# GpSimd in place of ScalarE for the second places of the high parts of Q and K

## Chip, cores and metric

The kernel runs on the 8 cores of one Trainium2 chip. Each core takes two of the 16 channels and runs the same program; no core speaks to another. The metric is the device time in microseconds of the slowest core. Several runs are made of a kernel and the median is quoted.

## What is computed

A state-space (S4D) kernel gives a 256 x 512 tensor for each of 16 channels. It goes through one transformer layer: layer norm, attention of 16 heads of 32 with rotary embedding on half of each head, residual and layer norm, then a gated feed-forward with ternary weights and 8-bit activations, residual and layer norm.

```
h = S4D(...)                                  # (16 channels, 256 tokens, 512)
Q, K, V = split(layernorm(h)*ln_w + ln_b @ W_in)
Q, K = rope(Q), rope(K)
ctx = softmax(Q K^T / sqrt(32)) V
h = layernorm(h + h + ctx @ W_out)
h = layernorm(h + ffn(h))                     # silu(bit(h,w1)) * bit(h,w2) -> bit(.,w3)
```

## The kernel before

The program is written engine by engine, in three phases: the S4D kernel, attention, and the feed-forward. Semaphores alone order the engines; each engine runs its own instructions in the order in which they are written. The tensors of one core are two channels of 256 tokens, taken as two tiles (t = 0 and 1) of 128 tokens.

For exactness, Q and K are used as sums of two fp16 numbers, a high and a low part. The tiles `qs` and `ks` hold three places of 32 columns for every head: Q as (high, low, high) and K as (high, high, low), so that one product over 96 rows gives high*high + low*high + high*low. For a tile of 128 tokens the places are filled by three kinds of instructions, each once for `qs` and once for `ks`:

- `high` (line 1338, copies on line 1342): ScalarE rounds the fp32 Q or K in `qk` to fp16 in the first place, and counts semaphore `a_hi`.
- `high_again` (line 1344, copies on line 1347): ScalarE rounds the same fp32 once more into the second place, and counts `a_dup`.
- `low_parts` (line 1057, line 1060): VectorE or GpSimd writes fp32 minus high as the low part, and counts `a_lo`.

TensorE then transposes a tile in four groups of eight heads (`stacks`, line 1157; matmuls of line 1174). The first group of a tile waits for both counters:

```
if i % 4 == 0:
    pe.wait_ge(a_lo[t], 2 * (c + 2))
    pe.wait_ge(a_dup, 4 * (c + 1) + 2 * t + 2)
```

ScalarE copies each transposed group out of PSUM into `QT` or `KT` (`stack_out`, line 1349, copies on line 1359), except the last one, which VectorE copies (`last_stack_out`, line 1468). A group past the first two waits for a copy-out that frees its bank (`a_tout`).

The attention phase begins with an opening, which makes Q, K, V of channel 0 and the normalised input of channel 1. Then come passes c = 0, 1, 2. Pass 0 computes the scores, the exponentials (`exps`, line 1386) and the context of channel 0, and beside them Q, K and their tables for channel 1. In the code these bear c = 0, in the opening c = -1; the change touches those of c = -1 (tile 1 only) and of c = 0 (both tiles).

The order on each engine around the change:

- ScalarE, opening: `high`, `high_again` of tile 0, a `squash` of weights (line 188), two `stack_out`, `high`, `high_again` of tile 1, five more `stack_out`, and two `projection.high` (line 393) of channel 1's input.
- GpSimd, opening: `low_parts` of tile 0, then scalar work on one column for the weights' scale (`arctanh.start`, line 1848, and one `halve` of eleven small instructions, lines 1853 to 1865), then two `first_norm.inverse_deviation` (line 1764), which give the inverse deviations of channel 1's two tiles. Pass 0 goes on with two more halvings, a series, and the rotation (lines 1051 to 1055) of channel 1's tile 0.
- VectorE, opening: `low_parts` of tile 1, `values_out` (line 1463), `first_norm.statistics` (line 1754), `last_stack_out`, then `first_norm.normalise` (lines 1769 and 1771) of both tiles, which waits for `inverse_deviation`; then `values_out` and two `projection.low` (line 398).
- TensorE, opening: the `stacks` and the product for V (lines 351 to 354), then the transposes of channel 1's normalised input (line 387). Pass 0 then starts with eight score products (line 1237) and the first projection for channel 1, which waits for `projection.low`.

In pass 0 ScalarE runs, in this order: two squashes, `high` of tile 0, `exps(0)`, `high_again` of tile 0, `exps(1)`, `high` of tile 1, `exps(2)`, `high_again` of tile 1, `ctx_high(0)` (line 1391), a squash, `exps(3)`, `ctx_high(1)`, a squash, four `stack_out`. GpSimd runs the rotation, `low_parts` of tile 0, the sums of exponentials `sum_keys` (line 1109), `context_low(0)` (line 1103), `low_parts` of tile 1, `context_low(1)`, `context_low(2)`, and then the scalar work for the second and third weights.

Of the kernel before, what the change touches and what calls it, by code (L numbers as in the profile page):

```python
# [952 lines left out]
def attention_phase(nc, ctx, block, ps, X, mats, io, attn, weights, front, first_norm, norm, projection, ring_full, ring_free):  # L953
# [22 lines left out]
    qs, ks = (sb(n, [P, 2, HEADS, 3, DH], F16) for n in ("qs", "ks"))  # L976
# [19 lines left out]
    a_hi, a_dup = sem("a_hi"), sem("a_dup")  # L996
# [65 lines left out]

    SUMMED = (1, 2)

    def direct(c, g):

        return c == B - 1 or g not in SUMMED
# [19 lines left out]
    @block.gpsimd  # L1087
    def _(pool):
        norm.constants(pool)
        pool.memset(front.half[:], -0.5).then_inc(a_set, 1)  # L1090
        front.arctanh.constants(pool)
        pool.wait_ge(a_set, 1)

        low_parts(pool, -1, 0)
        front.arctanh.start(pool, slice(0, 1))
        front.arctanh.halve(pool, slice(0, 1))
        for t in range(TT):
            first_norm.inverse_deviation(pool, 1, t)

        def it(c, cur, nxt, nn, prev):  # L1100
            def context_low(g):
                pool.wait_ge(a_chi, 4 * c + g + 1)
                pool.tensor_tensor(CT_lo[:, g, :], cf[:, g % 2, :], CT_hi[:, g, :], ALU.subtract).then_inc(a_clo, 1)  # L1103

            def sum_keys(g):

                for y in (2 * g, 2 * g + 1):
                    pool.wait_ge(a_exp, 8 * c + y + 1)
                    pool.tensor_tensor(psum_ring[y % 4], PT[:, y % 4, :, 0, :], PT[:, y % 4, :, 1, :], ALU.add).then_inc(a_sum, 1)  # L1109

            first, second, third = (slice(w, w + 1) for w in range(3))
            if c == 0:
                for _ in range(Arctanh.HALVINGS - 1):
                    front.arctanh.halve(pool, first)
                front.arctanh.series(pool, first)
            if nxt:
                pool.wait_ge(a_rope[1], 4 * (c + 1))
                rotate(pool, Ring(c, cur, nxt, nn, prev), 0, a_rope[0], c + 1)
                low_parts(pool, c, 0)
            if c == 1:  # L1120
                for _ in range(Arctanh.HALVINGS - 1):
                    front.arctanh.halve(pool, second)
                front.arctanh.series(pool, second)
            if prev and cur:
                norm.inverse_deviation(pool, c - 1)
            if c == 1:
                front.arctanh.start(pool, third)
                for _ in range(Arctanh.HALVINGS):
                    front.arctanh.halve(pool, third)
                front.power(pool, 0)  # L1130
                front.power(pool, 1)
            if cur and not direct(c, 1):
                sum_keys(1)
                sum_keys(2)
            if cur:
                context_low(0)
            if nn:
                for t in range(TT):
                    first_norm.inverse_deviation(pool, c + 2, t)
            if nxt:  # L1140
                low_parts(pool, c, 1)
            if cur:
                context_low(1)
            if cur:
                context_low(2)
            if c == 0:
                front.arctanh.start(pool, second)
                front.arctanh.halve(pool, second)
            if cur:
                context_low(3)  # L1150
            if c == 1:
                front.arctanh.series(pool, third)
        run(pool, it)

    @block.tensor
# [181 lines left out]
    def _(act):  # L1337
# [30 lines left out]
        for i in range(2):  # L1368
            stack_out(-1, opening, i)
        high(-1, 1)  # L1370
        high_again(-1, 1)
        for i in range(2, 7):
            stack_out(-1, opening, i)
        for t in range(TT):
# [2 lines left out]
        def it(c, cur, nxt, nn, prev):  # L1377
            r = Ring(c, cur, nxt, nn, prev)

            def exps(g):  # L1380
                for pr in range(2):
                    y = 2 * g + pr
                    act.wait_ge(a_st, 8 * c + y + 1)
                    if y >= 4 or prev:
                        act.wait_ge(a_pv, 4 * c + y // 2 - 1)
                    act.activation(PT[:, y % 4].rearrange("p h k q -> p h (k q)"), ps[:, PAIRS[pr], :], ACT.Exp,  # L1386
                                   scale=SCALE).then_inc(a_exp, 1)

            def ctx_high(g):
                act.wait_ge(a_ctx, 4 * c + g + 1)  # L1390
                act.copy(CT_hi[:, g, :], cf[:, g % 2, :]).then_inc(a_chi, 1)  # L1391

            if c == 0:
                for i in range(weights.QUARTERS):
                    weights.sum_abs(act, 1, i)
                weights.squash(act, 1, 0)
                weights.squash(act, 1, 1)
            if c == 1:
                weights.squash(act, 2, 0)
                weights.squash(act, 2, 1)  # L1400
                weights.squash(act, 2, 2)
            if nxt:
                high(c, 0)
            if cur:
                exps(0)
            if nxt:
                high_again(c, 0)
            if cur:
                exps(1)
            if nxt:  # L1410
                high(c, 1)
            if c == 1:

                for t in range(TT):
                    act.wait_ge(norm.out, t + 1)
                    front.sum_squares(act, 0, t, t)
            if cur:
                exps(2)
            if nxt:
                high_again(c, 1)  # L1420
            if cur:
                ctx_high(0)
            if c == 0:
                weights.squash(act, 1, 2)
            if cur:
                exps(3)
                ctx_high(1)
            if c == 1:
                front.quantise(act, 0)
            if c == 0:  # L1430
                weights.squash(act, 1, 3)
            if nxt:
                for i in range(4):
                    stack_out(c, r, i)
            if cur:
                ctx_high(2)
            if c == 1:
                front.inputs_out(act, 0, 0, 3)
            if nxt:
                stack_out(c, r, 4)  # L1440
                stack_out(c, r, 5)
            if cur:
                ctx_high(3)
            if c == 1:

                act.activation(front.set_in[:], front.set_in[:], ACT.Silu).then_inc(front.K["f_table"], 1)
                front.quantise(act, 1, (0,))
            if nxt:
                stack_out(c, r, 6)
                for i in range(weights.QUARTERS):  # L1450
                    weights.sum_abs(act, 2, i)
            if nn:
                for t in range(TT):
                    projection.high(act, r.of("X", t), t)
# [811 lines left out]
```

## Time and profile before

| | us |
|---|---|
| median of 3 runs | 261.32 (260.77 to 262.5) |
| the profiled execution, its time | 262.09 |
| its span on the slowest core (core 0), first to last instruction | 260.2 |
| spans of the other cores | 256.7 to 259.2 |
| busy on core 0: VectorE, ScalarE, TensorE, GpSimd | 213.0, 184.0, 183.7, 177.2 |

All rows are of core 0, in microseconds from the start of its span. ACT is ScalarE, DVE is VectorE, POOL is GpSimd, PE is TensorE. In a timeline a row is: start, length, engine, line, operation, output and inputs, shape, count, and in brackets the idle time before it with what ended it.

### The profile page before, as it was taken

Reading aid. Unit: us, or ns where it says so; the run is one execution under the profiler, and the core shown is the slowest. Engines: PE = TensorE matmul, PEld = TensorE weight load, DVE = VectorE, ACT = ScalarE, POOL = GpSimd, SP = SyncE. Lnnn points to the kernel's source line nnn. Section 1 sums busy time; section 2 is a strip of 40 time slices with the busy share of each in tenths; the row PEclk is TensorE's granted clock in tenths of the full one; section 3 lists DMA queues with packets and bytes.
Section 4 is the critical chain, followed back from the end, with each engine's and each line's share of the span. In section 5 each row is a group of like instructions: output and inputs, shape, how many; then the busy total and the mean of one; then the engine's idle time right before and its main releaser. Section 6 shows DMA issues by size and latency. Waiting matters only on the chain.

```text
span 260.2 us, 5393 instructions; the slowest of 8 cores (256.7 to 260.2 us)
## 1 busy us (share of the span) xinstructions
PE 183.7 (71%) x2078; PEld 99.3 (38%) x2078; DVE 213.0 (82%) x369; ACT 184.0 (71%) x261; POOL 177.2 (68%) x271
## 2 busy tenths in 40 slices
PE   0199337387064898899788977459959797979781
PEld 0034107254044445465344544224434243434340
DVE  3899996996796689888869894999499978898973
ACT  2896776568964539975889897458554799787630
POOL 2698998899997108877568577788747767763500
PEclk9999955767955599999979999956999989999998
DMA  6998352522395299800002957200000000010011
GB/s 123 292 342 284 130 193 78 107 59 83 101 188 199 81 301 320 288 6 0 0 3 39 304 168 266 115 3 0 3 0 0 4 0 0 0 44 0 0 68 54
DMA packets 8665, 27.61 MB, mean 106 GB/s; under 512 B 1712, under 2 KB 1712, under 8 KB 7472
## 3 DMA queue, kind: packets, MB, share of 16 engines
q1 hardware_dynamic: 8640, 27.27, 33.9%
q8 instruction: 16, 0.26, 0.4%
q14 instruction: 9, 0.07, 0.1%
HBM read 23.86 MB, written 1.05 MB: 96 GB/s over the span
## 4 chain that ended last, share of the span: by engine, by line
POOL 32%; PE 18%; DVE 16%; issue 16%; ACT 12%; DMA 3%; SPq 1%; POOLq 0%; DVEq 0%; ACTq 0%
PE ps L2005 3%; DMA attn_ln<-L_attn_ln_b 3%; PE ps L351 2%; PE ps L641 2%; PE ps L352 2%; ACT slot L188 2%; PE ps L354 2%; POOL CT_lo L1103 2%; PE ps L609 2%; POOL PT L1959 1%; POOL arctanh L1862 1%; DVE cf L1510 1%; POOL w_chunk L1109 1%; POOL arctanh L1856 1%; POOL arctanh L1863 1%
## 5 line engine op out<-in xcount | busy, mean ns | idle before, releaser
L2016 PE MATMUL ps<-w,wi_hi 128*128 128x512 f16 x128 | 30.9, 395 | 1.9 <-DVE PT L2138 0.9
L188 ACT ACTIVATE slot<-slot,w_inv 128x2048 f32<-128x2048 f32 x12 | 23.6, 1996 | 10.0 <-DVE w_inv L183 9.4
L641 PE MATMUL ps<-w 128*32 128x32 f32 x512 | 14.3, 234 | 20.8 <-DVE w L905 13.3
L1959 POOL TENSOR_TENSOR PT<-PT,wi_hi 128x512 f32<-128x512 f32 x15 | 19.2, 1292 | 9.7 <-ACT QT L2036 5.2
L641 PEld LDWEIGHTS ps<-w 128*32 128x32 f32 x512 | 13.0, 146 | 25.1 <-DVE w L905 15.1
L2016 PEld LDWEIGHTS ps<-w,wi_hi 128*128 128x128 f16 x128 | 12.5, 101 | 18.5 <-DVE PT L2138 2.6
L351 PE MATMUL ps<-wi_hi,xT_hi 128*128 128x512 f16 x48 | 19.2, 400 | 0.1
L352 PE MATMUL ps<-wi_lo,xT_hi 128*128 128x512 f16 x48 | 19.2, 400 | 0.0
L1386 ACT ACTIVATE PT<-ps 128x1024 f32<-128x1024 f32 x16 | 15.5, 1022 | 5.1 <-PE ps L1296 5.1
L1499 DVE TENSOR_REDUCE mneg<-ps 128x4 f16<-128x1024 f32 x16 | 18.8, 1213 | 0.2 <-PE ps L1237 0.2
L263 PE MATMUL ps<-slot,lnb_b 128*128 128x512 f32 x24 | 13.3, 722 | 6.4 <-DMA slot<-L_attn_W_in 6.4
L1510 DVE RECIPROCAL cf<-ps 128x256 f32<-128x256 f32 x8 | 14.0, 1752 | 3.1 <-PE ps L1280 3.0
L2055 ACT ACTIVATE KT<-ps,f_d 128x512 f32<-128x512 f32 x16 | 10.7, 677 | 5.5 <-PE ps L2016 5.5
L799 POOL TENSOR_TENSOR w<-ga,f_re 128x768 f32<-128x768 f32 x8 | 13.9, 1742 | 0.8 <-DVE ga L531 0.7
L1296 PE MATMUL ps<-QT,KT 112*128 112x256 f16 x64 | 10.5, 315 | 4.6 <-DVE QT L1532 3.4
L609 PE MATMUL ps<-ga,mats 128*128 128x512 f32 x8 | 7.4, 1027 | 7.8 <-DVE ga L531 5.5
L354 PE MATMUL ps<-wi_hi,xT_lo 128*128 128x512 f16 x48 | 12.6, 386 | 0.0
L1103 POOL TENSOR_TENSOR CT_lo<-cf,CT_hi 128x256 f16<-128x256 f32 x8 | 7.3, 915 | 7.8 <-ACT CT_hi L1391 7.7
L2138 DVE TENSOR_TENSOR PT<-ps,KT 128x512 f32<-128x512 f32 x16 | 10.9, 684 | 1.5 <-ACT KT L2055 0.8
L1237 PE MATMUL ps<-KT,QT 96*128 96x256 f16 x64 | 9.1, 281 | 4.2 <-DVE mneg L1499 3.7
L195 DVE TENSOR_SCALAR w<-slot 128x2048 f16<-128x2048 f32 x8 | 12.0, 1504 | 0.0
L1060 POOL TENSOR_TENSOR qs<-qk,qs 128x512 f16<-128x512 f32 x3 | 3.7, 1222 | 11.9 <-ACT qs L1342 11.9
(305 smaller groups left out, 633.6 us busy)
## 6 DMA issues: line engine op xcount, KB each, us to landing
slot<-L_ffn_w SPq DMA_DIRECT2D x12, 1024.0 KB, 8.9
w_chunk<-L_ffn_w SPq DMA_DIRECT2D x8, 512.0 KB, 4.7
slot<-L_attn_W_in SPq DMA_DIRECT2D x4, 768.0 KB, 12.2
f_re<-w SPq DMA_DIRECT2D x4, 288.0 KB, 2.9
f_im<-w SPq DMA_DIRECT2D x4, 288.0 KB, 3.5
slot<-L_attn_W_out SPq DMA_DIRECT2D x1, 1024.0 KB, 17.5
wi_hi<-L_ffn_g SPq DMA_DIRECT2D x1, 1024.0 KB, 11.2
out<-X SPq DMA_DIRECT2D x4, 256.0 KB, 2.0
```

The source lines that it names most:

```text
L188: act.activation(self.piece(i), self.piece(i), ACT.Tanh, scale=self.inv[:, w:w + 1]).then_inc(self.squashed, 1)
L263: ins = pe.matmul(self.ps[:, 2 + n, :], self.lnb_b[:, k, :], self.wi[:, k, n * D:(n + 1) * D], start=(k == 0), stop=(k == KD - 1))
L351: pe.matmul(out, ah(k), bh(k), start=(k == 0), stop=False)
L352: pe.matmul(out, ah(k), bl(k), start=False, stop=False)
L354: ins = pe.matmul(out, al(k), bh(k), start=False, stop=(k == KD - 1))
L641: ins = pe.matmul(ps[QUADRANT * e:QUADRANT * (e + 1), bank, col + lo:col + NY * NB], r1[:, b, hh].rearrange("p u v -> p (u v)"), src[:, hh ...
L799: tt(t1[:, b, :, 1:], ga[:, h, :].unsqueeze(2).to_broadcast(tshape), f_re[:, h, Y].unsqueeze(3).to_broadcast(tshape), ALU.mult).then_inc(s ...
L1386: act.activation(PT[:, y % 4].rearrange("p h k q -> p h (k q)"), ps[:, PAIRS[pr], :], ACT.Exp, scale=SCALE).then_inc(a_exp, 1)
L1499: dve.tensor_reduce(mneg[:, j % 2, 4 * (j // 2):4 * (j // 2) + 4], ps[:, PAIRS[j % 2], :].rearrange("p b (h k) -> p (b h) k", h=2), AX.X, ...
L1510: dve.reciprocal(cf[:, g % 2, :], ps[:, bank, S:2 * S]).then_inc(a_inv, 1)
L1959: pool.tensor_tensor(u3[:, cols], v[:, cols], g3[:, cols], ALU.mult).then_inc(K["f_u3"], 1)
L2016: ins = pe.matmul(ps[:, 2 * i + j % 2, :], qT[:, t, i, k, :], wT[:, k, 512 * j:512 * j + 512], start=(k == 0), stop=(k == KD - 1))
```

## The change

The copy into the second place moves from ScalarE to GpSimd, for tile 1 of the opening and for both tiles of pass 0. GpSimd reads the fp16 first place where ScalarE had read the fp32 source. Tile 0 of the opening stays with ScalarE. In the opening GpSimd waits for the two counts that ScalarE still gives `a_dup`, so that the counter rises in the order that TensorE expects.

```diff
+    def high_copied(pool, c, t):
+        for q, (dst, first, second) in enumerate(((qs, 0, 2), (ks, 0, 1))):
+            pool.wait_ge(a_hi, 4 * (c + 1) + 2 * t + q + 1)
+            pool.tensor_copy(dst[:, t, :, second, :], dst[:, t, :, first, :]).then_inc(a_dup, 1)
+
     def direct(c, g):
...
         low_parts(pool, -1, 0)
+        pool.wait_ge(a_dup, 2)
+        high_copied(pool, -1, 1)
         front.arctanh.start(pool, slice(0, 1))
...
                 low_parts(pool, c, 0)
+                high_copied(pool, c, 0)
...
                 low_parts(pool, c, 1)
+                high_copied(pool, c, 1)
...
         high(-1, 1)
-        high_again(-1, 1)
...
                 exps(0)
-            if nxt:
-                high_again(c, 0)
...
                 exps(2)
-            if nxt:
-                high_again(c, 1)
```

The order of instructions on GpSimd in the opening, from the low parts of tile 0 to the first steps of the scalar work (in brackets the semaphores that an instruction waits for). Before:

```order
L1060 TENSOR_TENSOR qs<-qk,qs 128x16x32 [waits a_hi,a_set]
L1060 TENSOR_TENSOR ks<-qk,ks 128x16x32 [waits a_hi]
L1848 TENSOR_SCALAR arctanh<-w_mean 128x1 [waits w_inverted,g_set]
L1853 TENSOR_SCALAR arctanh<-arctanh 128x1 [waits g_chain]
L1854 TENSOR_SCALAR arctanh<-arctanh 128x1 [waits g_chain]
L1856 TENSOR_TENSOR arctanh<-arctanh 128x1 [waits g_chain]
```

The same place after the change:

```order
L1060 TENSOR_TENSOR qs<-qk,qs 128x16x32 [waits a_hi,a_set]
L1060 TENSOR_TENSOR ks<-qk,ks 128x16x32 [waits a_hi]
L1068 COPY qs<-qs 128x16x32 [waits a_hi,a_dup]
L1068 COPY ks<-ks 128x16x32 [waits a_hi]
L1852 TENSOR_SCALAR arctanh<-w_mean 128x1 [waits w_inverted,g_set]
L1857 TENSOR_SCALAR arctanh<-arctanh 128x1 [waits g_chain]
L1858 TENSOR_SCALAR arctanh<-arctanh 128x1 [waits g_chain]
L1860 TENSOR_TENSOR arctanh<-arctanh 128x1 [waits g_chain]
```

Two copies, which wait for the high parts of tile 1, now stand between the low parts of tile 0 and the scalar work; line numbers past the new function are larger by 4 or more.

The order on ScalarE in the opening, tile 1 and what follows. Before:

```order
L1359 COPY QT<-ps 96x8x128 [waits ring_full1]
L1342 CAST qs<-qk 128x16x32 [waits a_rope1]
L1342 CAST ks<-qk 128x16x32
L1347 CAST qs<-qk 128x16x32
L1347 CAST ks<-qk 128x16x32
L1359 COPY KT<-ps 96x8x128 [waits a_t] x2
L1359 COPY QT<-ps 96x8x128 [waits a_t] x2
```

And after:

```order
L1368 COPY QT<-ps 96x8x128 [waits ring_full1]
L1351 CAST qs<-qk 128x16x32 [waits a_rope1]
L1351 CAST ks<-qk 128x16x32
L1368 COPY KT<-ps 96x8x128 [waits a_t] x2
L1368 COPY QT<-ps 96x8x128 [waits a_t] x2
```

The two copies of line 1347 are gone, and the copies out of PSUM follow the high parts at once.

The order on GpSimd in pass 0, from channel 1's rotation to the context's low parts. Before:

```order
L1055 TENSOR_TENSOR qk<-ro 128x32x16 [waits a_rope0]
L1060 TENSOR_TENSOR qs<-qk,qs 128x16x32 [waits a_hi]
L1060 TENSOR_TENSOR ks<-qk,ks 128x16x32 [waits a_hi]
L1109 TENSOR_TENSOR w_chunk<-PT 128x512 [waits a_exp] x4
L1103 TENSOR_TENSOR CT_lo<-cf,CT_hi 128x256 [waits a_chi]
L1060 TENSOR_TENSOR qs<-qk,qs 128x16x32 [waits a_hi]
L1060 TENSOR_TENSOR ks<-qk,ks 128x16x32 [waits a_hi]
L1103 TENSOR_TENSOR CT_lo<-cf,CT_hi 128x256 [waits a_chi] x2
```

And after:

```order
L1055 TENSOR_TENSOR qk<-ro 128x32x16 [waits a_rope0]
L1060 TENSOR_TENSOR qs<-qk,qs 128x16x32 [waits a_hi]
L1060 TENSOR_TENSOR ks<-qk,ks 128x16x32 [waits a_hi]
L1068 COPY qs<-qs 128x16x32 [waits a_hi]
L1068 COPY ks<-ks 128x16x32 [waits a_hi]
L1116 TENSOR_TENSOR w_chunk<-PT 128x512 [waits a_exp] x4
L1110 TENSOR_TENSOR CT_lo<-cf,CT_hi 128x256 [waits a_chi]
L1060 TENSOR_TENSOR qs<-qk,qs 128x16x32 [waits a_hi]
L1060 TENSOR_TENSOR ks<-qk,ks 128x16x32 [waits a_hi]
L1068 COPY qs<-qs 128x16x32 [waits a_hi]
L1068 COPY ks<-ks 128x16x32 [waits a_hi]
L1110 TENSOR_TENSOR CT_lo<-cf,CT_hi 128x256 [waits a_chi] x2
```

Each pair of copies stands right behind the low parts of its tile; the order on VectorE and TensorE is as it was.

## Rows read from the trace of the kernel before

**Rows 1.** The chain of waits, 105 to 110 us: start, length, work.
```profile
105.20 0.52 ACT ks L1347
105.72 1.82 ACT KT L1359 x2
...
108.51 0.65 PE ps L1174 x8
```
**Rows 2.** Timeline of POOL in the opening.
```profile
100.96 0.62 POOL L1848 TENSOR_SCALAR arctanh<-w_mean 128x1 f32<-128x1 f32 x1
...
107.46 0.26 POOL L1863 TENSOR_SCALAR arctanh<-arctanh 128x1 f32<-128x1 f32 x1
...
108.53 1.07 POOL L1764 TENSOR_TENSOR first_norm<-first_norm 128x1 f32<-128x1 f32 x2
```
**Rows 3.** Timeline of POOL later: a halving by itself, first and last step, and the next.
```profile
162.11 0.26 POOL L1853 TENSOR_SCALAR arctanh<-arctanh 128x1 f32<-128x1 f32 x1
...
166.59 0.19 POOL L1870 TENSOR_TENSOR arctanh<-arctanh 128x1 f32<-128x1 f32 x1
```
**Rows 4.** Groups of instructions of POOL: mean ns behind the bar's first number.
```profile
L773 POOL TENSOR_SCALAR qk<-qk 128x256 f32<-128x256 f32 x1 | 0.4, 405 | 0.1
```
**Rows 5.** One line of the kernel, L1060: ns minimum/median/maximum.
```profile
L1060 POOL TENSOR_TENSOR qs<-qk,qs x3: 1148/1157/1360, 98.5 to 142.5; 128x512 f16<-128x512 f32 x3
```
**Rows 6.** Timeline in pass 0: POOL and DVE side by side.
```profile
129.22 1.16 POOL L1060 TENSOR_TENSOR qs<-qk,qs 128x512 f16<-128x512 f32 x1 [3.17 <-ACT qs L1342]
129.80 1.12 DVE L1051 TENSOR_TENSOR ro<-qk,rope 128x512 f32<-128x512 f32 x1
130.34 1.61 POOL L1060 TENSOR_TENSOR ks<-qk,ks 128x512 f16<-128x512 f32 x1
```
**Rows 7.** Timeline of the opening: POOL, DVE and PE.
```profile
104.20 0.71 DVE L1060 TENSOR_TENSOR qs<-qk,qs 128x512 f16<-128x512 f32 x1
104.83 0.68 DVE L1060 TENSOR_TENSOR ks<-qk,ks 128x512 f16<-128x512 f32 x1
104.86 0.87 POOL L1857 TENSOR_SCALAR arctanh<-arctanh 128x1 f32<-128x1 f32 x1
...
109.80 0.14 DVE L1769 TENSOR_SCALAR first_norm<-first_norm 128x1 f32<-128x1 f32 x1
109.97 0.55 DVE L1771 TENSOR_SCALAR xh<-X,first_norm 128x512 f32<-128x512 f32 x1
...
111.58 1.04 PE L387 MATMUL ps<-mats,xh 128*128 128x128 f32 x8
```
**Rows 8.** The chain of waits, 112 to 114 us.
```profile
112.22 0.59 ACT xT_hi L393
112.83 0.70 DVE xT_lo L398
113.58 0.39 PE ps L351
```
**Rows 9.** Timeline of ACT in pass 0.
```profile
128.54 0.60 ACT L1342 CAST qs<-qk 128x512 f16<-128x512 f32 x1
...
136.34 1.94 ACT L1386 ACTIVATE PT<-ps 128x1024 f32<-128x1024 f32 x2 [0.85 <-PE ps L1296]
...
144.18 0.41 ACT L1391 CAST CT_hi<-cf 128x256 f16<-128x256 f32 x1 [0.85 <-DVE cf L1512]
```
**Rows 10.** Timeline of POOL in pass 0: the rotation's end, and the first idle time after it.
```profile
124.77 1.29 POOL L1055 TENSOR_TENSOR qk<-ro 128x512 f32<-128x512 f32 x1
...
150.50 0.67 POOL L1103 TENSOR_TENSOR CT_lo<-cf,CT_hi 128x256 f16<-128x256 f32 x1 [4.10 <-ACT CT_hi L1391]
```
**Rows 11.** Busy time by stretch: PE, PEld, DVE, ACT, POOL, then the granted clock.
```profile
128.00:130.00 2.00, 0.96 (x8) 0.71 (x8) 1.83 (x3) 2.00 (x4) 0.78 (x1) 1.00 0.00 0
...
132.00:134.00 2.00, 2.00 (x19) 0.84 (x21) 1.25 (x3) 2.00 (x4) 0.37 (x1) 0.50 0.03 8
134.00:136.00 2.00, 2.00 (x23) 0.88 (x16) 0.16 (x1) 1.49 (x3) 2.00 (x2) 0.68 0.00 0
```

## The prediction

> **What bounds the kernel now.** No engine is full: VectorE, the busiest, works 213.0 of 260.2 us, 82%. So I read the chain of waits first, at the three places where the change works, then each engine's timeline there, to see what stands next in line.
>
> In the opening the chain is ScalarE's: the second copy of the high parts, the copies out of PSUM, then the last group of transposes at 108.51 [rows 1]. The two copies of line 1347 for tile 1 are on the path that sets the end. GpSimd in that stretch looks far away: it does its scalar work from 100.96 and delivers the inverse deviations from 108.53 to 109.60 [rows 2]. VectorE takes them at 109.80, and TensorE transposes the normalised input at 111.58 [rows 7]. How early is GpSimd? From the start of the inverse deviations to the transposes the work needs 0.54 (half of 1.07) [rows 2], 0.14 and 0.55 [rows 7], and three hand-overs of some 0.05: 1.38 us. So they could start at 110.2 without harm: 1.7 us of slack, and that is the number to watch. From 111.58 xT_hi, xT_lo and the first projection of pass 0 at 113.58 follow without a gap [rows 8].
>
> In pass 0 ScalarE is not what ends last behind either pair of removed copies: before `exps(2)` it sits idle 0.85 us for TensorE's scores, and before `ctx_high(1)` 0.85 us for VectorE [rows 9]. GpSimd has 4.10 us idle before its third context part [rows 10].
>
> **What is removed.** Six ScalarE copies; each moves the chain by 0.52 [rows 1], so 1.04 us per tile, 3.1 us in all. In the opening the path would shorten by up to 1.04: the copies out of PSUM start that much sooner. In pass 0 I count nothing: after the first pair comes the wait for TensorE, which had been released by `exps(0)`, ahead of the removed copies; after the second pair comes the wait for VectorE. The freed time becomes idle time there.
>
> **What is added: the copy's length.** The trace has no GpSimd copy of 128x512. From below: a one-input instruction of 256 columns takes 0.405 us [rows 4] and one of a single column 0.19 [rows 3], so 0.84 ns a column, and 0.62 for 512. From above: the two-input instruction on the same tile, 1.157 us [rows 5]. I take 0.62, as the copy has one input. Both ends stay in the range.
>
> **When the copies run in the opening.** They wait for tile 1's high parts, which are there from 104.2 on, as VectorE's first low part, behind the same semaphore, starts at 104.20 [rows 7]. So GpSimd, done with tile 0's low parts by 100.96 [rows 2], stands still for 3.2 us; queued behind the wait are the halving, the inverse deviations and all of its work of pass 0. And both engines are released together: VectorE has two low parts to do, 0.71 and 0.68. Do they run at the same time? Rows of pass 0 say no: while GpSimd ran line 1060 from 129.22 to 130.38, VectorE's line 1051, issued at 129.80, took 1.12 [rows 6], where one of that size takes 0.71 [rows 7]; GpSimd's next took 1.61 instead of 1.16. In the opening itself GpSimd's small line 1857 took 0.87 beside VectorE's low part [rows 7]; by themselves such instructions of one column take 0.19 to 0.26 [rows 3]. So I add the four: 0.71 + 0.62 + 0.68 + 0.62, less some 0.2 of overlap at the seams, is 2.4, and the copies end at 106.6 instead of 105.4 (two times 0.62 from 104.2). TensorE's transposes of tile 1 start at about 106.5 instead of 105.9; of the 1.04 gained, some 0.45 is left there.
>
> The Trainium skill's page "SBUF — State Buffer" (section "SBUF: two separate sides") says that GpSimd shares a pair of ports with VectorE under an exclusive lock, which a VectorE instruction with two SBUF inputs also takes against a GpSimd instruction that reads SBUF. By that rule the sum is the one above; without it the copies would end at 105.4. The trace agrees, with the 1.12 and 1.61.
>
> **What is late next.** After the copies GpSimd must still do the start and one halving before the inverse deviations. By itself a halving takes 4.48 us (162.11 to 166.59) [rows 3], and the start, one instruction of one column, 0.19 and a gap of 0.1: 4.77. Before, the same work took 7.57 (100.96 to 108.53) [rows 2], because VectorE's two-input work up to 105.5 lay across it (line 1848 took 0.62, line 1857 0.87); past that, beside VectorE's statistics and reads of PSUM, the steps had their plain length again (0.26 at 107.46). So the inverse deviations begin at 106.6 + 4.8 = 111.4 instead of 108.53: 2.9 us later, 1.7 of it slack. The transposes come 1.38 later, at 112.8, and the first projection 2.0 us behind them, as before (111.58 to 113.58, with xT_hi and xT_lo between [rows 8]): at 114.8. **That is +1.2 us**, and the 0.45 on TensorE is lost in the wait.
>
> **Whether it is given back.** From 113.58 to the end of the projections the chain is TensorE's, then the weights' squashes, then ScalarE's high parts at 128.54 [rows 9]; all move together. GpSimd's rotation ended at 126.06 before [rows 10], 2.48 early; it moves by 2.9, the rest by 1.2, so 0.8 of cover is left. In pass 0 the two copies of tile 0 come behind low parts that contend with VectorE's rotation: I expect that rotation up to 0.7 late, and ScalarE, free 1.04 sooner there, to wait for it without loss, as it had 0.85 to spare. The sums of exponentials wait for exponentials that come no sooner than before. The copies of tile 1 fit in the 4.10 of idle time (1.2 to 2.3 us); TensorE needs them only for the second tile's transposes, some 3 us later. Behind pass 0 the chain goes on through GpSimd's scalar work, which begins behind the context part at 150.50; ScalarE's CT_hi releases it [rows 10] and moves with the rest. Nothing here gives back and nothing adds.
>
> **Sum.** Profiled execution 262.09 + 1.2 = 263.3; it stands 0.8 above the median of 261.32, so the median becomes 262.5. A measurement of this kernel can tell about 1%, 2.6 us, from no change, so this counts as no change.
>
> **Rivals.**
> - *The path breaks even.* If copies and low parts don't hinder each other, the copies end at 105.4, the inverse deviations start at 110.2, and the slack just covers it: no change, 261.3. Were the halving also faster, the gain would end at ScalarE's 1.04, at 260.3. For it: small instructions let a port go quickly. Against: the rows of 1.12, 1.61 and 0.87.
> - *The copy costs what a two-input instruction costs*, 1.157. Then 0.71 + 1.157 + 0.68 + 1.157 is 3.7, less 0.2, the copies end at 107.7, 2.3 later than at no hindrance: +2.3, 263.6. Against: the one-input row of 0.405 for 256 columns.
> - *TensorE's clock falls in the longer pause: slower by over 1%.* TensorE would idle from about 111.3 to 112.8 and do only short work until 114.8. In pass 0, some 2 us after TensorE was busy 0.96 of 2 us, the granted clock fell to 0.50 for 2 us and 0.68 for 2 us [rows 11], which costs 1.0 + 0.64 = 1.6. If the same followed here, during the first projection: 1.2 + 1.6, so 264.1. It decides if the projections of pass 0 run at the lower of the two levels (1.2 instead of 2.4 GHz). Against: the stretch ahead of the fall there was longer than the pause here, and the clock still stood at 1.00 within it.
> - *All of ScalarE's freed time counts*, and GpSimd's delay is covered: 261.3 - 3.1 = 258.2. Against it speak the two idle times of 0.85 and the wait of the normalise.
>
> **How the numbers follow.** Forecast 0.60 (262.5, own range 261.8 to 263.2 from the seams and hand-overs); breaking even 0.18; the dear copy 0.11; the clock 0.07; all of ScalarE's time 0.04. The range of 260.8 to 263.9 takes in the first three, with the spread of the runs shown, and leaves out the last two and a part of their edges. Slower by over 1% (above 263.9): the clock, and the upper edge of the dear copy, 0.10. Faster by over 1%: 0.04. Within 1%: 0.86.
>
> **What would show it.** Right: copies of about 0.6 us, the later blocked; inverse deviations at about 111.4; ScalarE idle longer before xT_hi; pass 0 beginning about 1.2 us later against the opening's low parts, and the same distance from there to the end; ScalarE idle about 1 us more before `exps(2)` and `ctx_high(1)`. Wrong: normalise still waiting for nothing and TensorE's transposes earlier than before; copies over 1 us; or ScalarE without idle time in pass 0, which would mean that its copies had set the pace.

## The result and the profile after

The changed kernel takes 263.55 us (median of 20 runs, 261.62 to 272.02) against 261.81 of before beside it: a ratio of 1.0069, 95% interval 1.0042 to 1.0097, or +1.8 us (1.1 to 2.5). The ratio leaves out the executions in which the cores of one die ran longer at a lower granted clock; the highest time, 272.02, is one of them. The forecast was 262.5 against a median of 261.32, +1.2. That difference lies inside the interval, near its lower end, and the change is under 1%, as forecast.

| | after |
|---|---|
| the profiled execution, its time | 262.36 |
| its span on the slowest core (core 0) | 260.6 |
| spans of the other cores | 256.7 to 260.3 |
| busy on core 0: VectorE, ScalarE, TensorE, GpSimd | 214.6, 181.2, 183.7, 178.9 |

ScalarE works 2.8 us less than before, GpSimd 1.7 and VectorE 1.6 more. Line numbers past the new function are larger by 4 to 9: line 1764 is now 1768, line 1342 is 1351.

The timeline of the opening on core 0, four engines, answers to [rows 2, 7, 8]:

```profile
98.41 1.36 POOL L1060 TENSOR_TENSOR qs<-qk,qs 128x512 f16<-128x512 f32 x1 [8.77 <-ACT qs L1351]
...
104.11 0.69 DVE L1060 TENSOR_TENSOR qs<-qk,qs 128x512 f16<-128x512 f32 x1
104.21 1.06 POOL L1068 COPY qs<-qs 128x512 f16<-128x512 f16 x1 [3.32 <-ACT qs L1351]
...
104.72 1.10 DVE L1060 TENSOR_TENSOR ks<-qk,ks 128x512 f16<-128x512 f32 x1
105.22 1.07 POOL L1068 COPY ks<-ks 128x512 f16<-128x512 f16 x1
...
106.27 0.18 POOL L1852 TENSOR_SCALAR arctanh<-w_mean 128x1 f32<-128x1 f32 x1
...
106.44 1.06 PE L1183 MATMUL ps<-f_ident,qs 128*96 128x128 f16 x16 [0.90 <-POOL ks L1068]
...
111.04 1.35 POOL L1768 TENSOR_TENSOR first_norm<-first_norm 128x1 f32<-128x1 f32 x2
...
111.62 0.15 DVE L1773 TENSOR_SCALAR first_norm<-first_norm 128x1 f32<-128x1 f32 x1 [2.10 <-POOL first_norm L1768]
...
112.51 0.63 PE L387 MATMUL ps<-mats,xh 128*128 128x128 f32 x4 [1.12 <-DVE xh L1775]
...
113.17 0.58 ACT L393 CAST xT_hi<-ps 128x512 f16<-128x512 f32 x1 [3.25 <-PE ps L387]
```

Read it downwards. GpSimd stands for 3.32 us until the high parts of tile 1 are there. Then VectorE and GpSimd are released almost together and take turns: VectorE's first piece has its plain length, every later piece holds the rest of the piece before it. At 106.27 GpSimd goes on to the scalar work that it had begun at 100.96 before [rows 2]. The inverse deviations begin at 111.04, VectorE waits for them for 2.10 us where [rows 7] show no wait, TensorE waits 1.12 and ScalarE 3.25. What the copies gave TensorE (its transposes of tile 1 end sooner) is lost in that wait.

Lengths of the moved copies, one line of the kernel on core 0 (ns minimum, median, maximum):

```profile
L1068 POOL COPY qs<-qs x3: 800/1062/1602, 104.2 to 145.3; 128x512 f16<-128x512 f16 x3
L1068 POOL COPY ks<-ks x3: 608/804/1073, 105.2 to 146.9; 128x512 f16<-128x512 f16 x3
```

The shortest, 0.61 us, was issued while VectorE ran a reciprocal that reads PSUM; the copies that took 0.80 and more were issued beside work of VectorE that reads SBUF. In kernels below (inverse deviations first, order mended) copies of pass 0 ran with VectorE idle, and these took 0.61 as well. So 0.61 is the copy by itself.

Pass 0 on core 0, timeline of ScalarE, GpSimd and VectorE, answers to [rows 6, 9, 10]:

```profile
129.61 0.60 ACT L1351 CAST qs<-qk 128x512 f16<-128x512 f32 x1
...
130.73 1.94 ACT L1394 ACTIVATE PT<-ps 128x1024 f32<-128x1024 f32 x2
130.87 1.12 DVE L1051 TENSOR_TENSOR ro<-qk,rope 128x512 f32<-128x512 f32 x1
...
132.96 0.80 POOL L1068 COPY qs<-qs 128x512 f16<-128x512 f16 x1
133.71 0.80 POOL L1068 COPY ks<-ks 128x512 f16<-128x512 f16 x1
134.07 0.98 DVE L1055 TENSOR_TENSOR qk<-ro 128x512 f32<-128x512 f32 x1
...
135.08 0.62 ACT L1351 CAST qs<-qk 128x512 f16<-128x512 f32 x1 [0.26 <-DVE qk L1055]
...
136.95 1.94 ACT L1394 ACTIVATE PT<-ps 128x1024 f32<-128x1024 f32 x2 [0.73 <-PE ps L1305]
...
144.79 0.41 ACT L1399 CAST CT_hi<-cf 128x256 f16<-128x256 f32 x1 [1.88 <-DVE cf L1516]
...
146.88 0.61 POOL L1068 COPY ks<-ks 128x512 f16<-128x512 f16 x1
...
151.10 0.67 POOL L1110 TENSOR_TENSOR CT_lo<-cf,CT_hi 128x256 f16<-128x256 f32 x1 [2.98 <-ACT CT_hi L1399]
```

The rows of before, core 0, at which the distances below start and end:

```profile
98.50 1.36 POOL L1060 TENSOR_TENSOR qs<-qk,qs 128x512 f16<-128x512 f32 x1 [8.70 <-ACT qs L1342]
...
129.67 1.94 ACT L1386 ACTIVATE PT<-ps 128x1024 f32<-128x1024 f32 x2
```

A core's start differs from core to core, so I measure from one row that the change doesn't touch: GpSimd's first low part of tile 0 in the opening (line 1060, at 98.50 before, 98.41 after). From there to the high parts of pass 0 it is 128.54 - 98.50 = 30.04 before [rows 9] and 129.61 - 98.41 = 31.20 after: +1.16. The first exponentials stand 1.12 behind that in both. In the experiments "the start of the exponentials" means this distance to the first exponentials: 31.17 on all eight cores of before, 32.32 to 32.45 on seven cores of after and 32.69 on one.

### The profile page after: what moved, and what is told of

Same layout as the page of the kernel before. It is cut to its first block, busy times and chain, and to the rows that moved or that the text cites. A ratio compares the mean times of both kernels' runs of the same rounds, so it can differ in the third digit from the quotient of the medians.

```text
span 260.6 us, 5394 instructions; the slowest of 8 cores (256.7 to 260.6 us)
## 1 busy us (share of the span) xinstructions
PE 183.7 (70%) x2078; PEld 99.3 (38%) x2078; DVE 214.6 (82%) x369; ACT 181.2 (70%) x255; POOL 178.9 (69%) x277
## 3 DMA queue, kind: packets, MB, share of 16 engines
HBM read 23.86 MB, written 1.05 MB: 96 GB/s over the span
## 4 chain that ended last, share of the span: by engine, by line
POOL 30%; PE 21%; DVE 20%; issue 15%; ACT 10%; DMA 2%; POOLq 0%; SPq 0%; DVEq 0%; ACTq 0%
PE ps L351 3%; PE ps L352 3%; PE ps L354 3%; PE ps L2009 3%; PE ps L641 2%; ACT slot L188 2%; DMA mats<-c_mats 2%; PE ps L1246 2%; POOL arctanh L1860 2%; PE ps L609 1%; POOL PT L1963 1%; POOL CT_lo L1110 1%; DVE cf L1514 1%; POOL w_chunk L1116 1%; POOL small L530 1%
## 5 line engine op out<-in xcount | busy, mean ns | idle before, releaser
L2020 PE MATMUL ps<-w,wi_hi 128*128 128x512 f16 x128 | 29.4, 379 | 3.2 <-ACT KT L2059 1.3
L263 PE MATMUL ps<-slot,lnb_b 128*128 128x512 f32 x24 | 12.4, 679 | 4.4 <-DMA slot<-L_attn_W_in 4.4
L2009 PE MATMUL ps<-slot,V 128*128 128x512 f16 x48 | 11.2, 379 | 0.8 <-DVE V L2134 0.8
L2106 DVE TENSOR_REDUCE f_am3b<-PT 128x1 f32<-128x512 f32 x16 | 10.7, 677 | 0.6 <-POOL PT L1963 0.5
```

Source lines behind the costliest of these rows:

```text
L2009: ins = pe.matmul(ps[:, last_bank(T), :], q3T[:, k, :], w3T[k // 4][:, k % 4, :], start=(k == 0), stop=(k == HID // P - 1))
L2020: ins = pe.matmul(ps[:, 2 * i + j % 2, :], qT[:, t, i, k, :], wT[:, k, 512 * j:512 * j + 512], start=(k == 0), stop=(k == KD - 1))
```

## Experiments

Each kernel was compared with before on the same chip. From the spans of every core in the runs compared come the two columns on cores: how far the mean span of the eight cores lies from that of before, and how far the slowest core's span does. These two are my own means over the runs (standard error of the first 0.1 to 0.2, but 0.3 with the inverse deviations first and 0.4 with eight delaying instructions). The start of the exponentials is from the profiled execution alone, while the columns on cores are means over several.

| kernel | ratio, 95% interval | mean core, us | slowest core, us | start of exponentials, us |
|---|---|---|---|---|
| changed kernel again | 1.0069 (1.0040 to 1.0098) | +1.28 | +1.99 | +1.15 to +1.25 |
| opening alone | 1.0068 (1.0040 to 1.0096) | +1.20 | +1.60 | +1.15 to +1.26 |
| pass 0 alone | 1.0009 (0.9990 to 1.0029) | +0.05 | +0.07 | 0.00 |
| the wait alone | 1.0003 (0.9980 to 1.0027) | +0.16 | +0.19 | 0.00 |
| wait and 4 instructions | 1.0039 (1.0012 to 1.0066) | +0.78 | +0.86 | +1.0 to +1.1, one core +1.4 |
| wait and 8 instructions | 1.0101 (1.0065 to 1.0137) | +1.90 | +2.97 | +3.75, one core +2.16 |
| inverse deviations first | 1.0144 (1.0102 to 1.0186) | +2.94 | +4.01 | +2.7 to +2.95 |
| GpSimd's order mended | 0.9995 (0.9976 to 1.0014) | +0.33 | +0.16 | -0.27, one core -0.17 |
| VectorE copies | 0.9963 (0.9929 to 0.9998) | -1.26 | -0.95 | -0.7 |
| VectorE copies, again | 0.9959 (0.9932 to 0.9986) | -1.38 | -1.21 | -0.4 to -0.7 |
| VectorE copies, order mended | 0.9993 (0.9963 to 1.0023) | -0.27 | -0.13 | -0.65, two cores -0.35 |
| VectorE in the opening, GpSimd in pass 0 | 0.9957 (0.9928 to 0.9986) | -1.57 | -1.29 | -0.65 to -0.75, one core -0.3 |

**The two halves of the change, each alone.** The first kernel has the changed opening and pass 0 as before; the second has the opening as before and the changed pass 0.

```diff
         low_parts(pool, -1, 0)
+        pool.wait_ge(a_dup, 2)
+        high_copied(pool, -1, 1)
...
         high(-1, 1)
-        high_again(-1, 1)
```

> Only the opening's tile 1 is copied by GpSimd; pass 0 is as before. Theory (GpSimd's copies delay the inverse deviations): these begin about 12.7 us after tile 0's first low part instead of 10.0, xT_hi of channel 1 comes 1.1 us later than before, and all up to exps(0) with it; time 1.0 to 1.9 us above the kernel before. Rival (pass 0 costs the time, by GpSimd and VectorE hindering each other): xT_hi still 1.1 us late, but the total within 0.5 us of before.

> Only pass 0's two tiles are copied by GpSimd; the opening is as before. Theory: up to exps(0) nothing moves (xT_hi 13.7 us and exps(0) 31.2 us after tile 0's first low part, as before); exps(2) and what follows come within 1 us of before, sooner where TensorE's clock falls for less long; time within 0.8 us of before. Rival (all of ScalarE's freed time counts): 2.0 us faster. Rival (pass 0 costs): 0.7 us or more slower.

The opening alone costs what the whole change costs (1.0068 against 1.0069). Pass 0 alone costs nothing, though its four copies sit in GpSimd's queue and ScalarE is rid of four. So the theory that ScalarE's time in pass 0 counts falls, and so does the one that GpSimd's copies there hinder.

**The wait without the copies.** Before, with one line more: GpSimd waits for the high parts of tile 1 and copies nothing.

```diff
         low_parts(pool, -1, 0)
+        pool.wait_ge(a_hi, 4)
```

> The kernel before, with one wait added on GpSimd in the opening (for both high parts of tile 1, ahead of the scalar work); no copy moves. Theory (1.7 us of slack): GpSimd goes on at about 6.3 us after tile 0's first low part, the inverse deviations begin at about 11.3 to 11.6 instead of 10.0, and xT_hi moves by 0 to 0.2 us; total within 0.5 us of before. Rival (any lateness of GpSimd here is paid in full): xT_hi 1.3 us or more late, total 1.3 us slower.

The timeline of GpSimd on core 0 shows the wait, and the inverse deviations late:

```profile
102.66 0.19 POOL L1849 TENSOR_SCALAR arctanh<-w_mean 128x1 f32<-128x1 f32 x1 [3.80 <-ACT ks L1343]
...
107.75 1.36 POOL L1765 TENSOR_TENSOR first_norm<-first_norm 128x1 f32<-128x1 f32 x2
```

In that execution the first low part stood at 96.38, so the inverse deviations come 11.37 behind it, where before it was 108.53 - 98.50 = 10.03 [rows 2]. 1.34 us late, and the exponentials start where they did: the slack is at least that (on other cores the lateness was up to 1.42, with the same outcome). The wait is free; the copies behind it are what overdraws.

**GpSimd late by known amounts.** The same wait, and behind it four or eight instructions of one column that compute a number nobody uses (1.40 and 2.43 us in all on core 0).

```diff
+        pool.wait_ge(a_hi, 4)
...
+        for _ in range(4):          # 8 in the second kernel
+            front.arctanh.chain.link(pool.tensor_scalar(...))
```

> The kernel before with the added wait on GpSimd and four more one-column instructions behind it (0.29 us each with their gaps, 1.2 us in all); ScalarE still makes every copy. Theory (the delay is the whole cost): inverse deviations at 12.6 us after tile 0's first low part, xT_hi 0.9 us late (14.6), exps(0) 0.9 late (32.1); time as much above before as the opening alone costs, less 0.3: +0.6 to +1.5. Rival (something of the copies themselves, not GpSimd's lateness, costs): xT_hi late, but time within 0.4 of before.

> As the last one, with eight instructions (2.3 us). Theory: xT_hi 2.0 us late (15.7), exps(0) 2.0 late (33.2), time 1.1 us above the kernel with four and 1.7 to 2.9 above before, in proportion to the delay. Rival (the surplus of 0.6 us over the delay comes from where TensorE's clock falls in pass 0, which follows from when pass 0 runs): the time does not grow in proportion, and the cores' distance from exps(0) to exps(2) differs from the kernel with four.

With four, the inverse deviations come 2.5 late in place of 1.34, and the exponentials some 1.05: what exceeds 1.45 arrives. The changed kernel says the same: 111.04 - 98.41 = 12.63 is 2.60 later than 10.03, and 1.16 of it arrives. So the slack is 1.45, against the 1.7 worked out ahead. No copy moved in these kernels, so lateness of GpSimd by itself delays the exponentials. With eight, the time (1.0101, about +2.7) lies where it was expected, but not for the expected reason, as the exponentials came 3.75 late and not 2.0. TensorE on core 0 shows why, timeline, then busy time by stretch (PE, PEld, DVE, ACT, POOL, and behind them the granted clock):

```profile
111.22 0.63 PE L387 MATMUL ps<-mats,xh 128*128 128x128 f32 x4 [1.81 <-DVE xh L1776]
112.03 0.75 PE L387 MATMUL ps<-mats,xh 128*128 128x128 f32 x4 [0.18 <-DVE xh L1776]
...
114.28 0.63 PE L351 MATMUL ps<-wi_hi,xT_hi 128*128 128x512 f16 x1
```

```profile
111.00:112.00 1.00, 0.63 (x4) 0.43 (x5) 0.89 (x4) 0.12 (x1) 0.83 (x4) 1.00 0.00 0
112.00:113.00 1.00, 0.97 (x7) 0.81 (x7) 0.97 (x2) 0.65 (x2) 0.80 (x3) 0.69 0.07 16
113.00:114.00 1.00, 1.00 (x6) 0.75 (x5) 0.76 (x2) 1.00 (x2) 0.72 (x4) 0.50 0.00 0
```

After a pause of 1.81 us and short work the granted clock falls to 0.50, the lower of the two levels: a matmul of 512 columns takes 0.63 in place of 0.38. Seven of the eight cores show it, with pauses of 1.78 to 1.82. Core 3, whose pause was 1.86, kept 1.00, and there the exponentials start 2.16 late in place of 3.75. The difference, 1.59, is the price of the fall, and it matches the 1.6 of the prediction's clock rival. This is one execution, the one with the longest mean core of the six; the mean over all six, +1.90, suggests that on fewer cores the clock fell in the others, which were not profiled. In the changed kernel the pause is 1.12 and the clock stayed at 1.00 through the opening on every core of both profiled executions. So the rival's mechanism exists, and this change did not set it off.

**GpSimd's order.** If the lateness comes from the scalar work between copies and inverse deviations, it should go when that work stands behind them. The first kernel does only that. The second also moves one halving behind pass 0's rotation, and the series behind the second context part.

```diff
         high_copied(pool, -1, 1)
-        front.arctanh.start(pool, slice(0, 1))
-        front.arctanh.halve(pool, slice(0, 1))
         for t in range(TT):
             first_norm.inverse_deviation(pool, 1, t)
+        front.arctanh.start(pool, slice(0, 1))
+        front.arctanh.halve(pool, slice(0, 1))
```

> The changed kernel with only the inverse deviations moved ahead of the scalar work; all of that work still stands ahead of the rotation. Theory (GpSimd works in order, so the 7 us of scalar work must be paid at the next delivery): xT_hi 0.3 us sooner than before, but the rotation ends some 3.5 us later than before and exps(0) comes 1.0 to 1.6 us late; time 0.8 to 2.0 above before. Rival (the rotation has enough slack): exps(0) 0.3 us sooner, time as in the reordered kernel.

> The changed kernel with GpSimd's scalar work moved out of the way: the inverse deviations right behind the copies, the third halving behind the rotation, the series behind context part 1. Theory: the inverse deviations begin when the statistics are there (about 9 us after tile 0's first low part), xT_hi comes 0.3 us sooner than before, bounded by TensorE's V product, exps(0) 0.3 us sooner; time 0.3 to 1.2 us below the kernel before, 1.5 to 2.5 below the changed one. Rival (the copies cost by hindering VectorE, not by GpSimd's order): still 0.7 us or more above before.

The first missed its expectation by far: +3.8 us. Its opening is mended (xT_hi 0.13 to 0.26 earlier than in before), but the timelines of GpSimd and ScalarE, core 0, show the new waits:

```profile
106.28 0.55 POOL L1768 TENSOR_TENSOR first_norm<-first_norm 128x1 f32<-128x1 f32 x1 [1.28 <-DVE first_norm L1763]
107.28 0.55 POOL L1768 TENSOR_TENSOR first_norm<-first_norm 128x1 f32<-128x1 f32 x1 [0.46 <-DVE first_norm L1763]
...
126.29 1.71 POOL L1052 TENSOR_TENSOR ro<-qk,rope 128x256 f32<-128x256 f32 x1
...
128.76 1.26 POOL L1055 TENSOR_TENSOR qk<-ro 128x512 f32<-128x512 f32 x1
...
130.06 0.62 ACT L1351 CAST qs<-qk 128x512 f16<-128x512 f32 x1 [3.06 <-POOL qk L1055]
```

GpSimd now stands 1.28 and 0.46 for the statistics of the inverse deviations, and all of its scalar work comes behind that wait; one step of the rotation also takes 1.71, where it took 0.73 in the changed kernel. The rotation ends at 130.02, and ScalarE waits 3.06 us for it. In the changed kernel the rotation's last step ran from 127.16 to 128.43, 1.18 before ScalarE could use it. So two deadlines stand in GpSimd's queue. In before it is 1.45 us ahead of the one, and the rotation 2.48 ahead of the other (126.06 against 128.54 [rows 9, 10]); work taken off the one falls on the other. The second kernel, with one halving out of the way, brings the exponentials 0.27 earlier than in before and the time back to that of before (0.9995). It missed its expectation of 0.3 to 1.2 below before, since its mean core is 0.33 longer though it starts the exponentials earlier; where it loses that was not tried apart. But the 1.8 of the changed kernel is gone. With the delays above, that shows GpSimd's order as the mechanism of the loss: in the opening the copies are the same, contend with VectorE in the same way (1.06 and 1.07 us on core 0 in both) and the lateness is gone.

**VectorE does the copies.** Two kernels: before, with the opening's two copies on VectorE behind its own low parts; and the changed kernel with the opening's copies there and pass 0's on GpSimd.

```diff
         high(-1, 1)
-        high_again(-1, 1)
...
         low_parts(dve, -1, 1)
+        dve.wait_ge(a_dup, 2)
+        high_copied(dve, -1, 1)
```

> The kernel before, with VectorE making the opening's two copies of tile 1 behind its low parts; pass 0 as before. Theory: each copy takes 0.2 to 0.4 us, the transposes of tile 1 start 0.2 us later than before, the V product ends 0.7 us sooner, xT_hi and exps(0) 0.5 to 0.8 us sooner (30.4 to 30.7); time 0.2 to 1.0 below before. Rival (the copies on VectorE delay the statistics and with them the normalise): xT_hi not sooner, time within 0.3 of before or above.

> VectorE's copies alone once more, beside the combination on one chip: the first comparison gave 0.9963 with an interval that nearly reaches 1. If the gain of 0.7 us that the records show at exps(0) is real, 0.995 to 0.998 again; if it was the spread of where the clock falls, nearer to 1.

> The opening's copies of tile 1 on VectorE (0.28 us each), GpSimd's order as in before, pass 0's copies on GpSimd as in the changed kernel. If pass 0's part is worth nothing, the mean of the cores' spans falls by about the 0.7 to 1.2 us that VectorE's copies alone gave, ratio 0.995 to 0.998. Rival: GpSimd's copies in pass 0 take the gain back (as the reordered kernel with VectorE's copies seemed to say, whose low parts of pass 0 also began 1.4 us late behind a moved halving); then the ratio is 0.999 to 1.002.

The timeline of VectorE in the opening, core 0, of the first:

```profile
104.05 0.71 DVE L1060 TENSOR_TENSOR qs<-qk,qs 128x512 f16<-128x512 f32 x1
...
104.68 0.68 DVE L1060 TENSOR_TENSOR ks<-qk,ks 128x512 f16<-128x512 f32 x1
...
105.28 0.28 DVE L1068 COPY qs<-qs 128x512 f16<-128x512 f16 x1
105.48 0.28 DVE L1068 COPY ks<-ks 128x512 f16<-128x512 f16 x1
...
109.21 0.15 DVE L1775 TENSOR_SCALAR first_norm<-first_norm 128x1 f32<-128x1 f32 x1 [0.21 <-POOL first_norm L1770]
```

A copy takes 0.28 there, with 0.20 from start to start, against 0.61 on GpSimd. The Trainium skill's page "VectorE: DVE Perf Modes" (section "What auto-detection actually checks") says that the hardware chooses among faster modes by itself: one where every tensor is 16-bit with a step of 1, one where a single source and the destination lie in SBUF with outermost dimensions even or equal, and a third where both hold. The trace agrees in that 512 columns of fp16 pass in a third of the 0.63 from start to start of the two-input fp32 pieces above it; no run parts the mode from the smaller number of inputs. GpSimd's queue is as in before, with nothing new ahead of the inverse deviations, and all three runs are faster than before: 0.9963, 0.9959, 0.9957. It makes no measurable difference whether pass 0's copies stay on ScalarE or go to GpSimd. The mean core gains more (1.26 to 1.57) than the 0.4 to 0.7 by which the exponentials start earlier. In the profiled executions the rest is gained behind that start: from there to the end the mean of the eight cores is 129.20 to 129.86 us, against 130.35 to 131.07 in the three kernels with the opening's copies on ScalarE and no delay (before, pass 0 alone, the wait alone). Why was not tried.

**Both remedies together.** VectorE's copies in the opening and the mended order of GpSimd.

> The opening's copies of tile 1 on VectorE (0.28 us each there), GpSimd's order as in the reordered kernel (inverse deviations first, one halving behind the rotation, the series behind the second context part), pass 0's copies on GpSimd. If the opening's TensorE path and the inverse deviations are what decides, the normalise no longer waits for GpSimd (0.21 us in the kernel with VectorE's copies alone), exps(0) comes 0.7 to 1.0 us earlier than in before, ratio 0.9955 to 0.9975. Rival: GpSimd's rotation, now later by its wait for the statistics, ends last before the high parts, and the ratio is 1.000 or above.

This missed: 0.9993. Its interval still overlaps with what was expected, but the mean core (-0.27 in place of -1.57) parts it from the kernel with the same copies and the old order. Its exponentials start as early, so what it loses, it loses later. In the profiled executions the loss shows by the third group of exponentials, which comes 36.07 to 38.10 behind the opening's first low part, against 35.82 to 37.09 with the old order; on three cores the clock stood at 0.50 for over 6 us there, on none with the old order. That the moved halving is the cause of this was not tried apart.

**The changed kernel once more.** The first +1.8 stood above the +1.2 of the sum, so the kernel ran again, and the spans of all cores were compared.

> The changed kernel once more, beside before on one chip, to size the surplus: the opening's term alone gives +1.2 us (ratio 1.0046), the first comparison gave +1.8 (1.0069). If the surplus belongs to the kernel, this gives 1.006 to 1.008 again; if it was the spread of where TensorE's clock falls in pass 0, the ratio comes out nearer to 1.0046, and the cores' exponentials of group 2 again lie up to 2 us apart while exps(0) lies within 0.1 of each other. The granted clock of the opening's first projection stays 1.00 on every core, as TensorE pauses 1.1 us there and not 1.8 as with eight delaying instructions.

The ratio is the same, 1.0069. Each interval alone still holds 1.0046, which is +1.2; that three comparisons, with the opening alone, give 1.0068 to 1.0069 speaks for a surplus of the kernel and not of the runs. The mean core is 1.28 us longer and the slowest 1.99; for the opening alone it is 1.20 and 1.60. The cores are no longer as alike: the standard deviation of the eight spans of a run is 1.70 us where it is 1.41 in before. One place where they part is seen in the profiled execution of the changed kernel. ScalarE's exponentials on core 1, then on core 7, timelines:

```profile
127.31 3.77 ACT L1394 ACTIVATE PT<-ps 128x1024 f32<-128x1024 f32 x4
...
132.71 1.93 ACT L1394 ACTIVATE PT<-ps 128x1024 f32<-128x1024 f32 x2
```

```profile
128.13 1.94 ACT L1394 ACTIVATE PT<-ps 128x1024 f32<-128x1024 f32 x2
130.28 1.94 ACT L1394 ACTIVATE PT<-ps 128x1024 f32<-128x1024 f32 x2 [0.21 <-PE ps L1305]
135.61 1.94 ACT L1394 ACTIVATE PT<-ps 128x1024 f32<-128x1024 f32 x2 [1.99 <-PE ps L1305]
```

And the busy time by stretch of core 1, then of core 7, the granted clock behind POOL's:

```profile
130.00:132.00 2.00, 2.00 (x35) 1.05 (x28) 1.75 (x3) 1.42 (x3) 2.00 (x3) 1.00 0.03 8
132.00:134.00 2.00, 1.75 (x23) 0.84 (x21) 1.97 (x3) 2.00 (x4) 2.00 (x3) 1.00 0.00 0
```

```profile
130.00:132.00 2.00, 2.00 (x18) 0.89 (x20) 1.97 (x3) 1.79 (x3) 2.00 (x4) 0.50 0.00 0
132.00:134.00 2.00, 2.00 (x24) 0.94 (x20) 0.45 (x1) 1.36 (x3) 2.00 (x2) 0.50 0.03 8
```

From the first to the third group of exponentials core 1 needs 5.40 us and core 7 needs 7.48: on core 1 TensorE's clock stays at 1.00, on core 7 it is at 0.50 and ScalarE waits 1.99 for scores. Before, every core had a fall there (core 0's is in [rows 11]), and the third group came 37.75 to 38.72 behind the opening's first low part; after, it is 37.81 to 39.81. The cores stay apart to the end: the three with the longest fall (3, 5 and 7) end 163.5 to 165.2 behind that low part, the other five 161.9 to 162.3. In before it is 163.2 to 163.8 for the three with the longer fall and 161.3 to 161.8 for the others.

## Why the prediction was right, and where it was not

- *The bound and the slack.* Right in kind: nothing else than the inverse deviations ended the wait at the normalise. The slack was put at 1.7; the delayed kernels and the changed one itself put it at 1.45. Of the difference some 0.1 lies ahead of the transposes, which began 1.47 behind the inverse deviations and not 1.38, and 0.14 behind them: the first projection came 2.14 later (112.51 to 114.65) and not 2.0 "as before", as the second tile's transposes now wait 0.18 for their input. The working took the inverse deviations at 1.07 for two; they took 1.35.
- *The copy's length.* 0.62 forecast, 0.61 measured where VectorE was idle or read PSUM. The dear copy (1.157) falls.
- *The four pieces in turn.* Right, with more overlap at the seams than taken: they ran from 104.11 until GpSimd went on at 106.27, 2.16 and not 2.4, and ended 0.3 sooner than the 106.6 forecast. The Trainium skill's page "SBUF — State Buffer" (section "Who interferes with whom") says that the order of issue decides who blocks; the trace agrees: the piece issued first (0.69) kept its length, the three behind it took 1.06, 1.10 and 1.07.
- *What is late next.* From 106.27 to the inverse deviations it took 4.77 us, as worked out from the halving by itself; 111.04 in place of 111.4. Transposes at 112.51 (112.8 forecast), start of the exponentials +1.16 (+1.2 forecast). That this comes out so close is in part luck: the inverse deviations were 2.60 late and not 2.87, the slack 1.45 and not 1.67, and the two misses cancel. The break-even rival falls: the pieces did hinder each other, and it took GpSimd's mended order to break even.
- *Pass 0.* "Nothing here gives back and nothing adds" is right for the half alone (1.0009) and for the mean core. For a single core it missed: in the profiled executions core 1 had given back all of its 1.2 us by the third group of exponentials (37.81 against 37.75 in before), and core 3 had lost 0.7 more (39.75 against 37.78, where it started 1.24 late). ScalarE did idle longer ahead of `ctx_high(1)` (1.88 against 0.85 [rows 9]), but not ahead of `exps(2)` on core 0 (0.73 against 0.85): there VectorE's late rotation had held it 0.26, and TensorE's fall of clock, some 3.4 us in both, lay across other work of TensorE. The sign that the way from there to the end stays the same holds within the spread: from the first exponentials to the end the mean of the eight cores is 130.52 and 130.32 in the two executions of the changed kernel, and 130.35 to 131.07 in before, pass 0 alone and the wait alone.
- *The sum.* The step that was off in size is the last: the path of one core was added to the time of the slowest of eight. +1.2 is what the mean core shows (+1.20 and +1.28); the slowest shows +1.6 to +2.0. In absolute time the median of 263.55 lies above the forecast's own range (261.8 to 263.2) and beside the 263.6 of the dear copy, though the copy was not dear; 0.5 of that is the median of before, 261.81 here and 261.32 ahead. The profiled executions show the cores parting where the clock of pass 0 falls. Whether this makes the 0.4 to 0.7 stays open, since no run holds the clock there fixed, and two kernels speak against it as the whole cause: the one with four delaying instructions, with nearly the same lateness, had only 0.1 between the two, and pass 0 alone had its third group of exponentials 2.1 us apart (36.58 to 38.69) without any surplus. Nor does a shift at the exponentials always reach the end as it is: VectorE's copies gained 0.7 there and 1.3 on the mean core.
- *The clock rival.* It did not come in at a pause of 1.12 (1.5 was taken), and did at about 1.8 on seven of eight cores, with the price worked out. Only 0.7 us of pause lay between.
- *All of ScalarE's time* (258.2) falls with pass 0 alone: four of the six removed copies were worth nothing, and the two of the opening are worth about 1 us in time (0.7 at the start of the exponentials), if they go to an engine whose queue has nothing due behind them.

## What to carry to other kernels

Moving work off an engine on the path is paid by whatever is queued behind the work on the engine that takes it: list every deadline in that queue with its slack (here 1.45 us to the inverse deviations, 2.48 to the rotation) and compare it with the wait and the length of the moved work, not with the engine's busy share. A wait that is free alone may use up the slack that a short piece of work behind it needs. And where several cores must all finish, a sum along one core's path forecasts the mean core; the slowest can move by another amount (here 1.6 to 2.0 where the mean moved 1.2 to 1.3).

## What the hardware showed that was not expected

- In the opening, TensorE's granted clock fell to 0.50 after pauses of 1.78 to 1.82 us on seven cores and not after one of 1.86 on the eighth; after 1.12 on no core. The pause's length alone doesn't tell whether it falls.
- In pass 0 of one and the same execution of the changed kernel the clock stayed at 1.00 on three cores and stood at 0.50 for 6 to 7 us on three others, though all had started within 0.4 us of the same distance from the opening.
- A GpSimd copy of 128x512 fp16 took 0.61 with VectorE idle and 0.61 beside VectorE's reciprocal out of PSUM (line 1514). It took 1.60 beside VectorE's line 195, which has one fp32 input in SBUF, and 0.80 to 1.07 beside its two-input work in SBUF.
